# First attention pass on 64 contraction rows with two heads side by side, and a reordered entry into a six-layer linear transformer

## The diff under test

In the first pass only the first eight of the nine pairs are used, so a head has 64 rows. New tiles `q_pass1` and `k_pass1` hold two heads, on partitions 0 to 63 and 64 to 127, gathered by 16 more transfers an item; a unit is now one query tile, one stretch of up to 512 keys and two heads, in two banks. There are 24 units an item, before and after. Stretches beyond key 512 are reduced to `rowmax_far` and joined by one more operation. The ring of `qpack` and `kpack` has three places instead of four. In the linear transformer block 0 is projected before the first slot, between the router's transposes, whose copies move from VectorE to ScalarE; the routing arithmetic is spread over slots 0 to 5, the scaling by score over slots 2 to 5, and the scatter starts in slot 6 instead of slot 2. ScalarE runs one Exp first.

```diff
+PAIRS1 = PAIRS[:8]
-PACK_RING = 4
+PACK_RING = 3
+def pack_pass1(sp, g, i, done):
+    b, lo = i // 4, 4 * (i % 4)
+    cols = slice(2 * T * (i % 2), 2 * T * (i % 2 + 1))
+    for r, pair in enumerate(PAIRS1):
+        for qk, dst in ((0, g.q_pass1), (1, g.k_pass1)):
+            sp.dma_start(dst[r:P:len(PAIRS1), cols].rearrange("p (h t) -> p h t", t=T),
+                         g.parts_dram[pair[qk], qk, D * lo:D * (lo + 4), b * T:(b + 1) * T].rearrange("(h p) t -> p h t", p=2 * D)
+                         ).then_inc(done, 16)
...
-    UNITS = [(qt, [h, h + 1]) for qt in range(4) for h in (0, 2)] + [(qt, [h]) for qt in range(4, TB) for h in range(4)]
+    UNITS = [(qt, h, lo) for qt in range(TB) for h in (0, 2) for lo in range(0, (qt + 1) * P, 512)]
...
         def pe_unit(pe, i, u):
...
-            for n, h in enumerate(heads):
-                for lo in range(0, keys, 512):
...
-                    last = pe.matmul(buf[:, bank, 0:w], q_at(i, h, qt * P, P, KROWS), k_at(i, h, lo, w, KROWS),
-                                     start=True, stop=not diag)
+            for a in range(2):
+                half = slice(64 * a, 64 * a + 64)
+                last = pe.matmul(buf[:, a, 0:w], g.q_pass1[half, at + qt * P:at + qt * P + P], g.k_pass1[half, at + lo:at + lo + w],
+                                 start=True, stop=not diag)
+            if diag:
+                for a in range(2):
+                    last = pe.matmul(buf[:, a, w - P:w], g.ident16, g.mask_tok16, start=False, stop=True)
...
+            out = rowmax[:, h:h + 2, qt] if lo == 0 else rowmax_far[:, h:h + 2, qt - 4]
+            dve.tensor_reduce(out, buf[:, :, 0:w], X, ALU.max).then_inc(sc1_reduced, 1)
...
                 sp_stores(sp, 0)
                 sp.wait_ge(stored[0], 16 * 6)
+                pack_pass1(sp, g, 0, packed1_first)
                 pack(sp, g, 0, packed_first)
+                pack_pass1(sp, g, 1, packed1)
+                sp_stores(sp, 1)
                 pack(sp, g, 1, packed)
-                sp_stores(sp, 1)
                 for i in range(ITEMS):
                     sp_max(sp, i)
...
             def _(pe):
...
+                pe_first_flip(pe, 0)
+                pe_first_flip(pe, 1)
+                pe_first_turn(pe, 0)
+                pe_first_flip(pe, 2)
+                pe_first_flip(pe, 3)
+                pe.wait_ge(s.flip_kept, 2)
+                pe_project_q(pe, 0, 0)
+                pe_project_k(pe, 0, 0)
+                pe_route_turn(pe, 0)
+                pe_route_turn(pe, 1)
+                pe_first_turn(pe, 1)
+                pe_route_turn(pe, 2)
+                pe_route_turn(pe, 3)
+                pe_values(pe, 0, 0)
+                pe_first_turn(pe, 2)
                 pe_route_gate(pe)
-                slots(pe_slot, pe, True)
+                pe_keys(pe, 0, 0)
+                pe_first_turn(pe, 3)
+                slots(pe_slot, pe)
```

More of the change, by code:

```diff
@@ L237, in attention_and_ffn @@
     packed = new_sem("packed")
+    packed1_first = new_sem("packed1_first")
+    packed1 = new_sem("packed1")
     with ExitStack() as ctx:
@@ L514, in pe_unit @@
         def pe_unit(pe, i, u):
-            qt, heads = UNITS[u]
+            qt, h, lo = UNITS[u]
             buf = bank_free(pe, ("max", i, u))
             if u == 0:
-                after(pe, packed, i, PACKED, 0)
-            keys = (qt + 1) * P
-            for n, h in enumerate(heads):
-                for lo in range(0, keys, 512):
-                    w = min(512, keys - lo)
-                    bank = n + lo // 512
-                    diag = lo + w == keys
-                    last = pe.matmul(buf[:, bank, 0:w], q_at(i, h, qt * P, P, KROWS), k_at(i, h, lo, w, KROWS),
-                                     start=True, stop=not diag)
-                    if diag:
-                        last = pe.matmul(buf[:, bank, w - P:w], g.ident16, g.mask_tok16, start=False, stop=True)
+                if first(i):
+                    pe.wait_ge(packed1_first, PACKED1)
+                else:
+                    after(pe, packed1, i, PACKED1, 0)
+            w = min(512, (qt + 1) * P - lo)
+            diag = lo + w == (qt + 1) * P
+            at = (2 * (i % 2) + h // 2) * T
+            for a in range(2):
[5 more added lines that the diff above has]
+                    last = pe.matmul(buf[:, a, w - P:w], g.ident16, g.mask_tok16, start=False, stop=True)
             last.then_inc(sc1_ready, 1)
@@ L532, in pe_max @@
             buf = bank_free(pe, ("top", i, 0))
-            after(pe, sc1_reduced, i, NU, NU)
+            after(pe, max_joined, i, 1, 1)
             pe.transpose(buf[0:32, 0, 0:P], rowmax[:, :, :].rearrange("p r t -> p (r t)"), g.ident).then_inc(max_turned, 1)
@@ L567, in pe_item @@
         def pe_item(pe, i):
+            if first(i):
+                pe.wait_ge(packed_first, PACKED)
+            else:
+                after(pe, packed, i, PACKED, 0)
             after(pe, max_row, i, 16, 16)
@@ L657, in dve_unit @@
             buf = bank_of(("max", i, u))
[L658 to L662, removed]
+            out = rowmax[:, h:h + 2, qt] if lo == 0 else rowmax_far[:, h:h + 2, qt - 4]
+            dve.tensor_reduce(out, buf[:, :, 0:w], X, ALU.max).then_inc(sc1_reduced, 1)
         def dve_max(dve, i):
+            after(dve, sc1_reduced, i, NU, NU)
+            dve.tensor_tensor(rowmax[:, :, 4:TB], rowmax[:, :, 4:TB], rowmax_far[:, :, :], ALU.max).then_inc(max_joined, 1)
             src = bank_of(("top", i, 0))[0:32, 0, 0:P]
@@ L1334, in pe_down, with pe_first_flip, pe_first_turn, pe_route_turn @@
                 last.then_inc(s.f_ready, 1)
[L1336 to L1341, removed]
+        flips = [pj[0], pj[1], pn, pst]
+        xn_banks = [pa[:, 0, :], pa[:, 1, :], pn, pst]
+        def pe_first_flip(pe, k):
+            for j in range(4):
+                n = TB * SEQ(k) + TB - 1 - (4 * HALF(k) + j)
+                last = pe.matmul(flips[k][:, P * j:P * j + P], g.rev, g.xn[:, n, :], start=True, stop=True)
+            last.then_inc(s.flip_ready, 1)
+        def pe_first_turn(pe, k):
+            pe.wait_ge(s.flip_kept, k + 1)
+            if k >= 2:
+                pe.wait_ge(s.xt_ready, k - 1)
+            for j in range(4):
+                last = pe.transpose(pb[k % 2][:, P * j:P * j + P], x_tok[:, k, j, :], g.ident)
+            last.then_inc(s.flip_turned, 1)
+        def pe_route_turn(pe, b):
+            if b >= 2:
+                pe.wait_ge(s.flip_kept, b + 1)
+            for j in range(4):
+                last = pe.transpose(xn_banks[b][:, P * j:P * j + P], g.xn[:, 4 * b + j, :], g.ident)
+            last.then_inc(r.xn_turned, 1)
         def pe_route_gate(pe):
@@ L1396, in pe_slot @@
                     pe_up(pe, *i3, 1)
+                if ch == 8 and i2 == (0, 0):
+                    pe_route_counts(pe)
                 if ch == 8 and i3:
@@ L1449, in act_gelu, with act_first_flip, act_first_turned, act_xn_turned @@
             act.activation(h_t[:, c, :], pb[c % 2][:, :], ACT.Gelu, bias=g.cols[:, B1 + 4 * l + c:B1 + 4 * l + c + 1]).then_inc(s.gelu_done, 1)
+        def act_first_flip(act, k):
+            act.wait_ge(s.flip_ready, k + 1)
+            act.activation(x_tok[:, k, :, :].rearrange("p n c -> p (n c)"), flips[k][:, :], ACT.Copy).then_inc(s.flip_kept, 1)
+        def act_first_turned(act, k):
+            act.wait_ge(s.flip_turned, k + 1)
+            act.activation(x_t[:, k, :], pb[k % 2][:, :], ACT.Copy).then_inc(s.xt_ready, 1)
+        def act_xn_turned(act, b):
+            act.wait_ge(r.xn_turned, b + 1)
+            act.activation(xn_t[:, 512 * b:512 * b + 512], xn_banks[b][:, :], ACT.Copy).then_inc(r.xn_kept, 1)
         def act_route(act, t):
             if t == 0:
+                act.wait_ge(r.counts_ready, 1)
+                act.activation(n_earlier[:, :, :].rearrange("p a b -> p (a b)"), pb[0][:, :], ACT.Copy).then_inc(r.counts_kept, 1)
+                act.activation(n_tile[:, :, :].rearrange("p a b -> p (a b)"), pb[1][:, :], ACT.Copy).then_inc(r.counts_kept, 1)
+            if t == 2:
                 act.wait_ge(r.top_done, 1)
@@ L1456, in act_route @@
                 act.wait_ge(r.score_done, 1)
-                for n in range(NT):
-                    last = act.activation(xs[:, n, :], g.xn[:, n, :], ACT.Copy, scale=score[:, n:n + 1])
-                last.then_inc(r.scaled, 1)
+            if 2 <= t < 6:
+                for n in range(4 * t - 8, 4 * t - 4):
+                    act.activation(xs[:, n, :], g.xn[:, n, :], ACT.Copy, scale=score[:, n:n + 1]).then_inc(r.scaled, 1)
         def act_slot(act, i1, i2, i3, i4):
@@ L1597, in link, with dve_route_top @@
             dve.wait_ge(r.chain, chain.n)
[L1599 to L1604, removed]
+        def dve_route_top(dve, ch):
             wide = [P, NT, E]
             logit = pb[0][:, :].rearrange("p (n e) -> p n e", e=E)
[L1607 to L1615, removed]
+            if ch == 2:
+                dve.wait_ge(r.logits_ready, 1)
```

(83 more changed lines are left out.)

33 lines of the change are left out of this document (21 added, 12 removed).

## The computation

```
x [2, 1024, 128]
xn = layernorm(x)
s = attention(xn)                # 16 heads of 8, causal, softmax(q k / sqrt(8)) v, projections of low rank
g = silu(fp4_ffn(xn))            # block-quantised gated feed-forward
x = x + s * g
xn = layernorm(x)
s = flip(six layers(flip(xn)))   # linear attention with elu(.)+1, chunks, residual, layer norm, GELU feed-forward
g = silu(mixture(xn))            # shared expert + one of 32 experts a token: argmax of xn @ gate_w, sigmoid score
x = x + s * g
```

## Where the time went without the edit

| what | value |
|---|---|
| median of three runs | 1282.17 us |
| profiled execution, time / span | 1279.28 / 1277.3 us |
| TensorE / VectorE / ScalarE busy, whole span | 1148.0 / 860.8 / 659.3 us |
| the same, 140 to 420 us (attention) | 248.51 / 211.14 / 172.69 of 280 us, granted clock 0.96 |
| the same, 620 to 700 us (slots) | 77.18 / 58.17 / 40.73 of 80 us, granted clock 0.98 |
| granted clock, 40 to 80 us | 0.50 |

### Profiler output for the unedited kernel

One profiled execution on the slowest core, in us unless ns is written; L12 is line 12 of the kernel. 1 busy time (PEld: TensorE's weight loads), 2 busy tenths in 40 slices (PEclk: granted clock), 3 DMA queues, 4 the chain that ended last, 5 costly groups with the idle time before them and its releaser, 6 DMA issues.

```text
span 1277.3 us, 36079 instructions
## 1 busy us (share of the span) xinstructions
PE 1148.0 (90%) x14934; PEld 692.6 (54%) x14934; DVE 860.8 (67%) x2196; ACT 659.3 (52%) x1190; POOL 360.2 (28%) x346
## 2 busy tenths in 40 slices
PE   5678898889898678998999999999999999999996
PEld 3333334434443344655665666566566656658894
DVE  4668878687777457776777667777766777754634
ACT  3136665565566445444564554555555545444542
POOL 2001101111112200343454333344333333431414
PEclk9669999998999877998999999999999999989999
DMA  3311034101000000000000000000000000034882
GB/s 112 121 40 40 17 115 138 40 1 40 3 1 3 19 20 2 5 11 8 24 12 11 17 15 9 4 20 9 2 6 17 9 4 19 3 117 145 246 279 74
DMA packets 53120, 56.71 MB, mean 44 GB/s; under 512 B 6017, under 2 KB 40029, under 8 KB 52957
## 3 DMA queue, kind: packets, MB, share of 16 engines
q1 hardware_dynamic: 51197, 52.08, 13.5%
q0 software_dynamic: 1024, 2.10, 0.5%
q10 hardware_dynamic: 736, 0.23, 0.1%
HBM read 42.56 MB, written 11.73 MB: 43 GB/s over the span
## 4 chain that ended last, share of the span: by engine, by line
PE 49%; DVE 7%; issue 3%; POOL 2%; ACT 2%; DMA 2%; SPq 0%; POOLq 0%; DVEq 0%; ACTq 0%
PE lt_pa L1253 10%; PE lt_pb L1323 7%; PE lt_pb L1332 7%; PE lt_pn L1273 5%; PE lt_pn L1269 3%; PE lt_pj L1868 2%; PE lt_pst L1291 2%; PE lt_pj L1237 2%; PE lt_pj L1230 2%; PE lt_pj L1217 2%; PE lt_pb L1313 2%; DVE lt_a_m L1529 1%; DMA moe_sorted_out<-lt_sum_space 1%; POOL lt_xs L2191 1%; PE lt_pb L1302 1%
## 5 line engine op out<-in xcount | busy, mean ns | idle before, releaser
L637 ACT ACTIVATE probs<-p 128x512 f32<-128x512 f32 (+3 forms) x384 | 178.8, 491 | 146.8 <-PE p L544 115.1
L662 DVE TENSOR_REDUCE rowmax<-p 128x2 f32<-128x256 f32 (+5 forms) x192 | 177.0, 953 | 66.8 <-PE p L528 66.0
L1529 DVE TENSOR_TENSOR lt_a_m<-lt_pa,g_tri_incl 128x512 f32<-128x512 f32 x192 | 132.6, 690 | 102.0 <-PE lt_pa L1253 101.3
L1253 PE MATMUL lt_pa<-lt_by_parity 32*64 32x128 f32 x3072 | 175.3, 298 | 14.4 <-DVE lt_a_m L1529 11.0
L1706 POOL TENSOR_TENSOR lt_rstd<-lt_rstd,g_minus_half 128x4 f32<-128x4 f32 x48 | 49.1, 1023 | 366.5 <-DVE lt_rstd L1569 366.5
L1253 PEld LDWEIGHTS lt_pa<-lt_by_parity 32*64 32x64 f32 x3072 | 80.4, 132 | 127.6 <-DVE lt_a_m L1529 56.2
L541 PE MATMUL p<-g_qpack,g_kpack 75*128 75x512 bf16 (+3 forms) x384 | 125.8, 341 | 16.3 <-ACT probs L637 8.0
L525 PE MATMUL p<-g_kpack,g_qpack 72*128 72x512 bf16 (+3 forms) x384 | 109.3, 359 | 16.4 <-DMA g_kpack<-parts_dram 8.1
L1323 PE MATMUL lt_pb<-lt_y_t,lt_w 128*128 128x512 f32 x192 | 102.5, 637 | 0.8 <-ACT g_attn L1449 0.8
L1408 ACT ACTIVATE lt_feature_space<-lt_pj,g_cols_neg 128x512 f32<-128x512 f32 x48 | 32.9, 686 | 128.1 <-PE lt_pj L1209 84.9
L541 PEld LDWEIGHTS p<-g_qpack,g_kpack 75*128 75x128 bf16 x384 | 37.5, 99 | 108.8 <-ACT probs L637 63.0
(11 more groups left out here) (317 smaller groups left out, 2267.9 us busy)
## 6 DMA issues: line engine op xcount, KB each, us to landing
lt_by_parity<-in_L_ffn_routed_w_dram SPq DMA_DIRECT2D x48, 384.0 KB, 4.0
g_qpack<-parts_dram SPq DMA_DIRECT2D x72, 64.0 KB
g_kpack<-parts_dram SPq DMA_DIRECT2D x72, 64.0 KB
moe_sorted_x<-g_zeros SPq DMA_DIRECT2D x6, 512.0 KB, 6.7
lt_w<-in_L_attn_W_dram SPq DMA_DIRECT2D x12, 256.0 KB, 2.6
lt_sum_space<-moe_sorted_x SPq DMA_DIRECT2D x24, 128.0 KB, 4.0
moe_sorted_out<-lt_sum_space SPq DMA_DIRECT2D x24, 128.0 KB, 4.1
parts_dram<-probs SPq DMA_DIRECT2D x6, 256.0 KB, 3.3
```

The lines of the kernel that those rows point to most:

```text
L637: act.activation(probs[:, 4 * (s % 2) + r, P * j:512], p2[n % 2][:, P * j:512], ACT.Exp).then_inc(exp_done, 1)
L662: dve.tensor_reduce(rowmax[:, h:h + n, qt], src, X, ALU.max).then_inc(sc1_reduced, 1)
L1253: last = pe.matmul(pa[64 * par:64 * par + 64, bank, P * slot:P * slot + P], k_t[k % 2][rows_, CH * ch:CH * ch + CH], qz[k % 2][rows_, par: ...
L1529: dve.tensor_tensor(a_m[:, ch % 2, :, :, :, :].rearrange("p b s w i -> p b (s w) i"), pa[:, :, 0:VAR * CH].rearrange("p r (v i) -> p r v i ...
```

## On the chip

The kernel now needs 1.5% more time.

The changed kernel took 1300.41 us (median of four runs, 1295.58 to 1303.25) against 1282.19: a ratio of 1.0147, 95% interval 1.0109 to 1.0184. Slower by 1.5% where 1264 us was forecast. The profiled execution's span is 1300.6 us against 1277.3.

The account below looks back on a forecast made before the run. Attention was taken to be held mainly by TensorE's order of work, VectorE's reductions close behind. From 1282 us, attention -17, start +10 and transition -11 gave 1264 us, range 1246 to 1280.

Parts of the forecast that it names:

- The gain in attention: Attention's first pass: halved score matmuls, if 64-row halves run side by side, save about 2.5 us an item, 17 us in all.
- 6.4 us an item: First pass: 24 x 0.265 us saved if a pair costs as much as one matmul, part becoming waiting.
- TensorE's order of work: Attention, 140 to 420 us: holds it mainly, TensorE busy 89%, with VectorE's reductions (963 ns each) close behind.
- The loss at the start: Sync queue: 74 issues instead of 42 ahead of the running maximum's store, 0.70 us each; item 0 starts about 10 us later.
- The gain at the entry: Transition to linear attention: early projection 8 us off, shorter first slot 7 off, later slots 4 back; 11 us gained.
- Projecting block 0 ahead: Transition: projecting block 0 while the router's transposes run takes 8 us off the 30 us from first flip to first scores.
- 7 us shorter: First slot of the linear transformer: the routing chain and sixteen scalings leave it, taking another 7 us off.
- the 4 us allowed for: Next slots: the routing work spread over them gives back about 4 us, TensorE being busy 96% there and VectorE 73%.
- The strongest way to end slower: Halves run one after the other, start loses 10 us, routing links cost 8 instead of 4, projection's gain halved: about 1290 us.

## Afterwards

### Why the prediction was wrong

The main cause of the measured outcome, 1300.4 us instead of 1282.2, lies in attention and has two parts, each undone alone on the chip. The join of the two maxima (`rowmax` and `rowmax_far`) was put behind other work of VectorE; with it moved right behind the last reduction, the ratio to the kernel before fell from 1.0147 to 1.0086. And item 0's maximum was stored behind 74 transfers of the sync queue; with item 1's 18 transfers moved behind it, the ratio was 1.0059. With both, the kernel took 1.0019 (0.9992 to 1.0047) of the time before. The gain that was to pay for this, side-by-side matmuls, is not to be seen. The new entry with the attention of before took 0.9955, so that about 8 us (0.6%) of attention's loss is left with both causes undone; no run says what it is.

**The gain in attention, forecast at 17 us: this step failed, and it came out as a loss of 16.8 us.** Three things were wrong in it.

First, a pair of 64-row matmuls was taken to cost as much as one 72-row matmul, 0.265 us less for every two, 6.4 us an item. In the traces nothing was saved. From the start of a unit's first matmul to the start of the first one behind the unit and its masks TensorE needs 426 ns in the kernel before and 363 ns in the changed one; but the matmul ahead of the unit now holds it longer, 153 ns instead of 59 where that is a mask of 128 columns, 322 instead of 220 where it is a score of 512. Counted from the start of the matmul ahead, a unit takes 573 ns before and 595 after (means over the units at full clock, idle time taken out). TensorE in order of time shows why, first before, then after; the lines are two first-pass matmuls of 512 columns, the mask ahead of them and what comes behind:

```profile
232.75 0.22 PE L544 MATMUL p<-g_mask_key,g_ident 128*128 128x128 bf16 x1
232.81 0.59 PE L525 MATMUL p<-g_kpack,g_qpack 72*128 72x512 bf16 x2
233.24 0.22 PE L528 MATMUL p<-g_mask_tok,g_ident 128*128 128x128 bf16 x1
233.30 0.38 PE L541 MATMUL p<-g_qpack,g_kpack 75*128 75x512 bf16 x1
```

```profile
253.36 0.22 PE L562 MATMUL p<-g_mask_key,g_ident 128*128 128x128 bf16 x1
253.51 0.39 PE L542 MATMUL p<-g_k_pass,g_q_pass 64*128 64x512 bf16 x2
253.84 0.39 PE L559 MATMUL p<-g_qpack,g_kpack 75*128 75x512 bf16 x1
```

The two halves do run together (0.39 us for both, against 0.59). But the pair starts 0.15 us behind a mask where the wider matmuls start 0.06 us behind one, and the next score starts 0.33 us behind the pair, where a single wide matmul of 512 columns takes about 0.22 from start to start (0.43 for the two). Going into the 64-row arrangement and out of it again costs about 0.2 us, all that the pair saves: from the mask ahead to the score behind it is 0.55 us before, 0.06 of them for a mask within, and 0.48 after, without one. The 0.265 us were too much even without this: they are busy time of overlapping matmuls, while the widest take 0.22 from start to start. The Trainium skill, TensorEngine Tiling (Array Packing), Key Properties, says that a change of the tiling mode drains TensorE; the trace agrees, with about 0.2 us for both ways. The first pass's units stand between wide matmuls one by one, so every unit pays it. With every pair issued twice, the second pair, right behind the first, added 0.22 us where it had 512 columns (538 ns for such a unit instead of 322), the time of one wide matmul: the cost comes with the change of arrangement, not with the pair.

Second, TensorE's order of work, busy for 89%, was read as the main limit. What TensorE saves or adds reaches a step (the work of four exponentials, with two units of the next item) by about half: when the first-pass matmuls were cut so that a step had 0.26 us less of them, the reductions being short already, the step got 0.13 us shorter; issued twice they gave a step 0.36 us more than before and made it 0.18 us longer. With VectorE reducing only a quarter of the columns, a step at full clock got 0.21 us shorter and attention 31 us. So VectorE's reductions, which the change left as long as they were, hold the steps as well as TensorE, and the ends of the items more. With TensorE's time for a unit no shorter and the reductions as long as before, the 79 of 96 steps at full clock in both kernels took 279.7 us before and 280.4 after.

Third, the prediction did not look at where the added join stands, and had no term for it or for the clock. The join is 0.17 us of work, and it stood behind 2.1 us of other VectorE work in one item. TensorE must turn (transpose) an item's maxima behind it, and its waits before that grew from 11.9 to 17.8 us over seven items. TensorE's clock was granted at half (1.2 GHz) for 60.5 us of attention instead of 31.7, of which 51.2 and 17.1 us are stretches that begin in these waits or within 1.5 us behind them. With the join moved, the waits were 13.0 us, the time at half clock 36.3 us, and attention from first to last exponential 360.3 us instead of 373.0. The Trainium skill, TensorE: Matmul & The Clock Gate, section HAM oscillation, describes this pattern, waits between bursts of matmuls after which the next burst starts on the slow clock; the trace agrees in part: the changed kernel's turning matmul took 0.37 us, the slow clock's time, behind its two longest waits (3.30 and 3.25 us) and 0.27 us behind the other five (1.30 to 3.02 us), four of which the clock's fall followed within 1.5 us. Lighter work had a part too: with the matmuls issued twice and the waits still at 16.2 us, half clock fell to 36.7 us. How much of the 29 us at half clock each of the two brought was not separated; two executions of the same code differed by up to 11 us at half clock.

**The loss at the start, forecast at 10 us: right in its way, 8.0 us in the traces.** 74 transfers stood ahead of item 0's maximum, and the queue was at them until 78.9 us, while the maxima were turned at 65.4. The 32 transfers to 16 partitions went out every 0.64 us instead of 0.70, which is the difference. With 18 of them moved the first exponential came at 73.4 us instead of 84.0.

**The gain at the entry, forecast at 11 us: mostly not there.** Projecting block 0 ahead took 8.2 us off the way to the first scores, as forecast. But the first slot did not get 7 us shorter: from its values' projection to the next slot's took 25.8 us instead of 28.6, and it spent 3.4 us of that at half clock where it had been 13.7, which alone would account for the 2.8 us. The slots that now carry the routing then got longer by more than the 4 us allowed for: the next five such intervals were 29.1, 31.0, 31.5, 31.1 and 31.8 us against 27.6, 31.3, 33.6, 27.5 and 27.6, 6.9 us more. From first flip to the end, 1.6 us were left. With the attention of before the new entry took 0.9955 (0.9935 to 0.9976) of the time, a gain of 3 to 8 us, but its trace puts the difference into the attention, whose code is the same, so that what the entry itself is worth stays open.

**The strongest way to end slower** was named as the halves running one after the other, with 1290 us. The halves do run together, though the first pass gained nothing all the same, and the loss beyond the start came in the main from the join, which it did not name.

### What to carry to other kernels

An operation of 0.2 us added between a reduction and the engine that waits for it is to be placed in program order by who waits for it, not where its result is next needed: on an engine that works in program order it waits for everything ahead of it, here up to 2.1 us. Before a matmul is split over rows, count how often the array changes its arrangement and read the gap between the starts at such changes; here it cost about 0.2 us for each unit and took back the whole saving. Count such a saving from the start of the matmul ahead, since part of the cost stands there. A busy share of 89% says little about what a saving is worth while two other engines are passed the same buffers in turn; cutting or adding each engine's part alone measured it, and about half of TensorE's arrived.

### What the runs showed of the hardware

TensorE's granted clock in attention moved with small things: the same attention code ran with 31.7 us at half clock in one kernel and 20.5 us in another that differed only behind it, 4.5 us of time. Giving TensorE more work between waits nearly as long kept its clock higher: 36.7 us at half instead of 60.5 with the first-pass matmuls issued twice. The other way round there is one execution: when the first-pass matmul columns were cut to a quarter, the mean clock over attention was 0.95 instead of 0.98, since the half clock of the start lasted 25 us longer.

A pair of 64-row matmuls side by side takes the time of one (0.39 us for both at 512 columns), but between matmuls of more rows the matmul ahead of the pair held TensorE 0.09 to 0.10 us longer (153 instead of 59 ns for a mask, 322 instead of 220 for a score), and the pair itself 0.11 us longer than a single matmul of its width; a second pair right behind the first cost no more than one wide matmul, 0.22 us.
